# Transformer block: VectorE's order within a step, and the spacing of the last expert's work

**Profile.** How to read it: one execution, slowest core, us unless ns; L and a number is a source line. 1 busy time by engine, 2 the same in 40 slices (tenths; PEclk the granted TensorE clock), 3 DMA queues, 4 the chain that set the end, 5 groups by cost and what they waited for, 6 DMA issues and landing times.

```text
span 649.9 us, 11207 instructions
## 1 busy us (share of the span) xinstructions
PE 623.6 (96%) x3704; PEld 549.0 (84%) x3704; DVE 484.6 (75%) x906; ACT 421.2 (65%) x956; POOL 478.3 (74%) x396
## 2 busy tenths in 40 slices
PE   6899999999999999999999999999999999999986
PEld 6577888898989888898988989889888988889875
DVE  6668587886887768786778868877787867787665
ACT  4856786666767667666766667676666667666631
POOL 3585879777896868868697778968788686975642
PEclk9999999999999999999999999999999999999989
DMA  7320101002010111101111020100211000000001
GB/s 259 138 97 1 58 26 66 33 1 66 18 66 32 34 49 66 33 2 50 33 66 33 2 66 17 66 33 5 79 52 46 1 2 18 1 0 2 1 1 66
DMA packets 23192, 27.31 MB, mean 42 GB/s; under 512 B 1888, under 2 KB 16736, under 8 KB 23136
## 3 DMA queue, kind: packets, MB, share of 16 engines
q1 hardware_dynamic: 23136, 26.60, 12.1%
HBM read 25.55 MB, written 1.05 MB: 41 GB/s over the span
## 4 chain that ended last, share of the span: by engine, by line
PE 79%; DVE 8%; issue 5%; ACT 4%; POOL 1%; DMA 1%; SPq 0%; POOLq 0%; DVEq 0%; ACTq 0%
PE part_ps L519 12%; PE h_ps L615 12%; PE h_ps L617 11%; PE h_ps L616 11%; PE y_ps L642 6%; PE wo_ps L586 6%; PE h_ps L642 6%; PE o_ps L573 6%; PE s_ps L534 2%; PE s_ps L533 2%; PE s_ps L532 2%; PE pt_ps L559 2%; DVE unit_sb L1118 1%; DVE rot L1059 1%; DVE acc L1136 1%
## 5 line engine op out<-in xcount | busy, mean ns | idle before, releaser
L1118 DVE SCALAR_TENSOR_TENSOR unit_sb<-unit_sb,h_ps 128x512 f32<-128x512 f32 x128 | 87.6, 684 | 98.6 <-ACT unit_sb L833 98.6
L1272 POOL TENSOR_TENSOR h_lo<-unit_sb,h_hi 128x512 fp32r<-128x512 f32 x64 | 90.9, 1420 | 45.0 <-ACT h_hi L840 45.0
L840 ACT CAST h_hi<-unit_sb 128x512 fp32r<-128x512 f32 x128 | 79.7, 622 | 55.9 <-DVE unit_sb L1118 54.4
L615 PE MATMUL h_ps<-h_hi,w_hi 128*128 128x512 f32 x256 | 101.2, 396 | 2.5 <-POOL w_lo L1224 2.5
L1264 POOL TENSOR_TENSOR pt_lo<-pt,pt_hi 128x512 fp32r<-128x512 f32 (+1 forms) x62 | 79.7, 1285 | 30.2 <-ACT pt_hi L812 30.2
L803 ACT ACTIVATE st<-st,low 128x128 f32<-128x128 f32 x128 | 50.4, 396 | 78.4 <-DVE low L1049 78.4
L616 PE MATMUL h_ps<-h_lo,w_hi 128*128 128x512 f32 x256 | 100.2, 391 | 0.0
L617 PE MATMUL h_ps<-h_hi,w_lo 128*128 128x512 f32 x256 | 100.1, 391 | 0.0
L833 ACT ACTIVATE unit_sb<-h_ps 128x512 f32<-128x512 f32 x128 | 76.1, 595 | 36.5 <-PE h_ps L617 34.9
L1224 POOL TENSOR_TENSOR w_lo<-w_raw,w_hi 128x512 fp32r<-128x512 f32 x64 | 92.5, 1460 | 1.4 <-ACT w_hi L722 0.9
L1239 POOL TENSOR_TENSOR rot_sin<-swapped,sin_sb 128x512 f32<-128x512 f32 x48 | 62.7, 1307 | 39.5 <-ACT swapped L769 39.5
(11 more groups left out here) (157 smaller groups left out, 1909.0 us busy)
## 6 DMA issues: line engine op xcount, KB each, us to landing
w_raw<-in_L_ffn_w SPq DMA_DIRECT2D x16, 512.0 KB, 3.3
w_raw<-in_L_ffn_w SPq DMA_DIRECT2D x8, 1024.0 KB, 4.9
wa_raw<-in_L_attn_W_pack SPq DMA_DIRECT2D x16, 128.0 KB, 2.4
wa_raw<-in_L_attn_W_pack SPq DMA_DIRECT2D x8, 256.0 KB, 2.6
wo_raw<-in_L_attn_W_o SPq DMA_DIRECT2D x8, 256.0 KB, 2.6
acc<-in_L_attn_hidden SPq DMA_DIRECT2D x4, 256.0 KB, 3.4
out<-acc SPq DMA_DIRECT2D x8, 128.0 KB, 1.8
cos_sb<-in_cos SPq DMA_DIRECT2D x1, 512.0 KB, 5.6
```

The source lines that it names most:

```text
L615: nc.tensor.matmul(o, w_hi[:, k, cols], x_hi[:, k, toks], start=k == 0, stop=False)
L840: nc.scalar.copy(halves_of(layer)[0][:, c, :], unit_sb[:, c % 2, :]).then_inc(hhi_done, 1)
L1118: nc.vector.scalar_tensor_tensor(unit_sb[:, c % 2, :], unit_sb[:, c % 2, :], 1.0, h_ps[c % 2][:, :], ALU.add, ALU.mult).then_inc(silu_done, 1)
L1272: nc.gpsimd.tensor_tensor(lo[:, c, :], unit_sb[:, c % 2, :], hi[:, c, :].bitcast(F32), ALU.subtract).then_inc(hlo_done[0], 1)
```

**Timings so far.**

| what | value |
|---|---|
| time, median of 3 runs | 653.34 us (651.72 to 653.7) |
| profiled execution, own time | 652.58 us |
| its span | 649.9 us |
| TensorE matmul busy | 623.6 us (96%) |
| VectorE busy | 484.6 us (75%) |
| ScalarE busy | 421.2 us (65%) |
| GpSimd busy | 478.3 us (74%) |

**Computes.**

```python
xn = layernorm(x)                         # x: 1 x 1024 x 256
# attention: 16 query heads, 8 key/value heads of 128, window 128
qkv = xn @ W_pack
q, k = rope(q), rope(k)                   # x1*c - x2*s, x2*c + x1*s
k, v = causal_conv2(k, conv_k), causal_conv2(v, conv_v)
probs = softmax(where(mask, q @ k.T / sqrt(128), min))
attn = (probs @ v) @ W_o
# experts: 8, the best 4 of each token, inner size 512
h1 = silu(xn @ w1[e])
h2 = silu(h1 @ w2[e])
moe = sum_e gates[:, e] * (h2 @ w3[e])
out = x + attn + moe
```

**Patch.** In VectorE's step the cos product (`by_cos`) stands first, ahead of the high part, the accumulation and the low part of the attention output. From step 50 on a second plan of expert work, `thin_mixture`, is used: two pieces a step or one where there were four or two, through step 67, four steps after the last unit's own. The spare bank of steps 60 to 63 is no longer used. The last expert's w3 is split in steps 54 and 55 and not in 52 and 53.

```diff
+        THIN = 6 * TILES + 2
+        def thin_mixture(n):
+            quarter, second = divmod(n - THIN, 2)
+            e, half = EXPERTS - 1, quarter // 4
+            if quarter % 4 == 0 and quarter < 8:
+                return [("h", 1, e, half, 2 * second), None, ("h", 1, e, half, 2 * second + 1), None]
+            if quarter % 4 == 1 or quarter == 8:
+                tile = (quarter // 4 - 1) * (TILES // 2) + 2 * second
+                found = [(e, tile + t) if tile >= 0 else (e - 1, TILES + tile + t) for t in range(2)]
+                return [("y", *found[0]), None, ("y", *found[1]), None]
+            return [None, None, ("h", 2, e, half, 2 * (quarter % 4 - 2) + second), None]

         def mixture(g, i):
-            if is_number(g) and g == KV_HEADS - 1 and i >= 2:
-                tile = LAST_OUTPUTS.get(i)
-                return [None, None, tile and ("y", EXPERTS - 1, tile), None]
+            if TILES * g + i >= THIN:
+                return thin_mixture(TILES * g + i)
...
         def tiles_before(g, i):
-            if is_number(g) and g >= KV_HEADS - 1:
-                since = [piece for j in range(i) for piece in mixture(KV_HEADS - 1, j) if piece and piece[0] == "y"]
-                return UNITS if g == KV_HEADS else UNITS - TILES // 2 + len(since)
+            steps_before = range(THIN, TILES * g + i)
+            if steps_before:
+                thin = [piece for n in steps_before for piece in thin_mixture(n) if piece and piece[0] == "y"]
+                return TILES * (EXPERTS - 2) + TILES // 2 + len(thin)
...
         def drained(g, i):
-            return is_number(g) and TILES * g + i >= UNITS - TILES // 2
+            return False
...
-            for kind, ahead, k in REFILLS[i]:
+            for kind, ahead, k in REFILLS[i] + ([("w3", 1, i - 6)] if g == EXPERTS - 2 and i >= 6 else []):
                 n = g + ahead
                 first = 1 if kind in ("wa", "w1") else 0
+                if kind == "w3" and g == EXPERTS - 2 and i < 6:
+                    continue
...
             def add_gated(g, i, e, tile):
-                wait(dve, acc_done, TILES * g + i - 2)
+                wait(dve, acc_done, min(UNITS, TILES * g + i - 2))
...
             def step(g, i):                      # VectorE
+                pg, p = issued_before(g, i, 1)
+                rotated = part_exists(pg) and PARTS[p][0] != V_SLOT
+                if rotated:
+                    by_cos(pg, p)
                 _, i1, u1 = unit_at(g, i, -2)
                 if unit_exists(u1):
                     high_out(i1, u1)
...
                 if unit_exists(u1):
                     low_out(i1, u1)
-                pg, p = issued_before(g, i, 1)
-                rotated = part_exists(pg) and PARTS[p][0] != V_SLOT
-                if rotated:
-                    by_cos(pg, p)
```

More of the change, by code:

```diff
@@ L276, in unit_at @@
             return g + j // TILES, j % TILES, TILES * g + j
-        LAST_OUTPUTS = {step: TILES // 2 + n for n, step in enumerate((2, 3, 5, 6))}
+        THIN = 6 * TILES + 2
[9 more added lines that the diff above has]
+            return [None, None, ("h", 2, e, half, 2 * (quarter % 4 - 2) + second), None]
         def mixture(g, i):
```

**Effect.** Change in run time: +0.26%.

| | before | changed |
|---|---|---|
| time, median (11 runs each) | 653.19 us | 654.82 us |
| lowest to highest | 651.72 to 654.88 us | 653.97 to 656.48 us |
| ratio, changed to before | | 1.0026, 95% interval 1.0014 to 1.0039 |
| profiled execution: own time, span | 652.58, 649.9 us | 654.89, 653.0 us |

The changed kernel is 0.26% slower, where 647 us was forecast. The first view is the changed kernel's busy line on its page.

A forecast was written before the change was run, and what follows sets the result against it. TensorE's instruction stream was taken to bound the kernel, busy nearly without a gap up to about 610 us. 653.3 less 3 us (ahead of step 50) less 3.5 us (the end) gave about 647 us, range 641 to 652 us.

The forecast's parts named there:

- 3.5 us at the end: After step 50: TensorE ends near 636 instead of 647 us, less 3, 2 and 2.5 us given back, about 3.5 us gained.
- The cos product frees TensorE sooner: VectorE's step: the product ends some 1.2 us sooner; of 7.1 us of TensorE waits, 3 us gained ahead of step 50.
- TensorE's full-speed work behind step 49: From step 50 (about 540 us) TensorE has some 96 us of full-speed work, so could end near 636 us.
- The same matmuls spread through step 67 fill the gaps: Between 610 and 650 us TensorE is busy 29.4 of 40 us; spreading fills this, less 2 us for new small waits.
- the rival: Thin steps without the spare bank: TensorE gaps of 0.7 us in 14 steps, clock falling, near 658 us; slower 0.06.
- The stores begin behind the last output: Span's end: all eight stores follow the last expert output, near 5.3 us with the last addition against 2.9, giving back 2.5.
- The exposed chain at the end: Between last hidden chunk and its outputs: tanh, silu, high part, low part exposed, giving back 3 us of the 11.
- The strongest way to slower: Without the spare bank, thin steps wait for unfold and the probabilities' high and low parts; near 658 us, slower 0.06.

**Why the prediction was wrong.**

The forecast was 647 us, a gain of 3 us ahead of step 50 and of 3.5 us at the end. Measured: 654.82 us against 653.19 us. The change has two parts: VectorE's cos product, which frees the bank part_ps for TensorE's next projection, moves to the head of its step, and from step 50 on the last expert's work is spread over thinner steps that end with step 67. The main cause of the miss is this new spacing. With the cos product moved and the old spacing kept, the kernel took 646.68 us against 653.26 us; with the new spacing and the cos product where it was, 662.75 us. By the medians the spacing costs 9.5 us alone, and on top of the moved product it turns a ratio of 0.9916 into 1.0026, 7 us. Of these 7 us, 4.2 us came back when each output was stored as soon as it was complete (0.9962), 1.9 us when the one layer-2 unit of a thin step went to its head (0.9997), nothing clear of noise when the last expert's w2 splits were spread (1.0022), and 5.9 us with all three (0.9935).

In the profiled executions the span grew by 3.1 us: the stretch up to the end of step 10 took 0.5 us more, steps 11 to 49 took 4.9 us less, TensorE's matmuls behind step 49 took 3.6 us more, and the stretch behind the last matmul 4.0 us more.

**The cos product frees TensorE sooner: right, and the term was too small.** 3 us were forecast ahead of step 50; with the move alone it is 4.8 us from the end of step 10 to that of step 49, and the time fell by 6.6 us by the medians (5.5 us by the ratio). The reason given for taking less than the 7.1 us of waits, that some would pass to ScalarE's copies or come back elsewhere, did not come about: with the move alone TensorE waits for the product 1.0 us in the whole span, and no other wait grew at the end.

**TensorE's full-speed work behind step 49 is about 96 us: right.** With the move alone it is 104.3 us to the last matmul less 7.5 us of waits, 96.8 us.

**The same matmuls spread through step 67 fill the gaps, at 2 us of new small waits: this step failed.** From the end of step 49 to its last matmul TensorE needed 106.9 us before and needs 110.5 us now, where 101 us were forecast. The gaps of the last units did shrink (the waits of steps 58 to 65 fell from 7.5 to 2.7 us), but steps 50 to 57, which had 0.9 us of waits, have 5.9 us, so 8.7 us stand in steps 50 to 65 and 2.1 us behind them. Counted against the kernel with the move alone, in the profiled executions, from the end of step 49:

| us | cos moved alone | both parts |
|---|---|---|
| TensorE waits, up to its last matmul | 7.5 | 10.8 |
| TensorE running | 96.8 | 99.7 |
| behind the last matmul | 2.9 | 6.8 |
| sum | 107.3 | 117.3 |

The 10 us between the sums are more than the 7 us by the times, since the profiled execution of the kernel with the move alone was its fastest, 3.2 us below its median.

The waits have causes that runs showed. Halving the expert work shortens TensorE's part of a step (9.5 to 6.5 us in step 51) but not what the other engines must do in it. Step 51 had all four w2 splits of the last expert: 5.96 us in a row on GpSimd for the low parts and 2.17 us in a row on ScalarE for the high parts. TensorE then waited 2.8 us in step 52, 1.7 us of it for the cos product, which was late because VectorE had been idle for 1.2 us behind ScalarE, and 1.1 us for the probabilities' low part, which was late on GpSimd. With the splits spread these waits fell to 0.5 us, and 1.7 us came up in step 54 with a spell at half clock behind it, so the time stayed (ratio 1.0022).

In steps 54 to 57 the one layer-2 unit stood behind the projection. With the unit at the head of the step, the waits of these four steps fell from 2.7 to 0.1 us and the steps from 30.4 to 25.2 us. Step 55 of the changed kernel shows what made the cos product of step 56 late (start us, us; GpSimd, then VectorE):

```profile
574.90 1.30 POOL L1285 TENSOR_TENSOR h_lo<-unit_sb,h_hi 128x512 fp32r<-128x512 f32 x1 [3.47 <-ACT h_hi L853]
...
576.73 1.30 POOL L1252 TENSOR_TENSOR rot_sin<-swapped,sin_sb 128x512 f32<-128x512 f32 x1
```
```profile
578.06 1.76 DVE L1091 TENSOR_TENSOR rot<-rot,rot_sin 128x512 f32<-128x512 f32 x1 [0.77 <-POOL rot_sin L1252]
579.75 0.41 DVE L1062 TENSOR_REDUCE low<-st 128x2 f32<-128x256 f32 x1
...
581.85 0.68 DVE L1131 SCALAR_TENSOR_TENSOR unit_sb<-unit_sb,h_ps 128x512 f32<-128x512 f32 x1
...
583.05 0.68 DVE L1072 TENSOR_TENSOR rot<-part_ps,cos_sb 128x512 f32<-128x512 f32 x1
```

The low part of the layer-2 unit of the step before (574.90) stands ahead of the sine product on GpSimd, VectorE's turn waits 0.77 us for that product and then takes 1.76 us beside GpSimd's work, and the row minimum, silu and cos product (583.05) follow; TensorE waits 1.92 us for the last of them. With the unit first, the stretch from the start of the projection to the row minimum was 1.7 us instead of 4.7 us, the turn taking 0.68 us and waiting for nothing, while the rest up to the end of the cos product was no shorter (4.4 us against 4.0 us). The whole round from one projection to the end of the cos product took 8.7 us and then 6.1 us, where TensorE has 6.5 us of work in such a step. How much of the gain is the earlier sine product and how much the turn without GpSimd beside it, no run separates.

**The lower clock was in the rival, not in the sum.** Of the 2.9 us by which TensorE runs longer, 1.6 us are step 56: it took 10.25 us in the changed kernel and 8.66 us in the kernel with earlier stores, with the same 1.92 us of waits, because in the first the matmuls behind the wait started every 0.43 us. Of the other 1.3 us about 1 us goes with the number of waits, 12 against 6 behind step 49: the last matmul ahead of a wait runs to its end, some 0.16 us longer than the time after which the next one starts where there is no wait.

**The stores begin behind the last output: right, the term too small.** 5.3 us against 2.9 us were forecast from the start of the last addition to the span's end; it is 6.8 us, so the term is 3.9 us and not 2.5. With each output stored as soon as it is complete this stretch was 2.9 us, and the time fell to a ratio of 0.9962.

**The exposed chain at the end (3 us): near.** TensorE waits 2.1 us between the last hidden unit and its outputs.

The strongest way to slower named the right kind of loss, waits for the small pieces with the clock falling behind them, but for want of the spare bank, as 0.7 us in each of 14 steps and at a chance of 0.06. In the trace they are few and large: 2.8, 1.9 and 1.4 us in steps 52, 56 and 58. The chain that it named, the low part of the probabilities, has 2.7 us of the 8.7; the cos product has 3.9 us, which the first part of the forecast took to be out of the way. The spare bank is given up together with the new spacing, and no run keeps one without the other; in steps 60 to 63, where it was used, the changed kernel waits 1.3 us. With three things put right together (layer-2 unit first, w2 splits spread, outputs stored early) the kernel took 648.21 us against 651.80 us, ratio 0.9935, no better than the old spacing with the cos product moved. So even with these three put right the new spacing gives nothing: the waits up to the attention's end are still 6.8 us, now 3.6 us of them for the low part of the values. Whether a spacing with fewer thin steps would pay was not tried.

**What to carry to other kernels.**

Before spreading work of the bounding engine more thinly, add up what each other engine has in every single step that gets shorter, the periodic jobs (weight splits, stores) above all; GpSimd's average busy share of 73 to 74% says nothing about a step in which it has 6 us in a row, and ScalarE's 64 to 65% nothing about 2.2 us in a row at the wrong place. Then look where in the step the remaining piece stands on every engine, for its small operations push back those that the bounding engine waits for. A product that only frees a buffer for the bounding engine belongs at the head of its own engine's step: putting it ahead of three short operations was worth 0.8%.

**What the runs showed of the hardware.**

**The same wait is followed by a spell at half clock in one execution and not in another.** Here is TensorE in step 56 of the changed kernel:

```profile
583.88 0.47 PE L532 MATMUL part_ps<-xn_hi,wa_hi 128*128 128x512 f32 x1 [1.92 <-DVE rot L1072]
584.19 0.39 PE L532 MATMUL part_ps<-xn_lo,wa_hi 128*128 128x512 f32 x1
...
585.64 0.63 PE L628 MATMUL h_ps<-h_hi,w_hi 128*128 128x512 f32 x1
586.07 0.63 PE L629 MATMUL h_ps<-h_lo,w_hi 128*128 128x512 f32 x1
```

The starts are 0.43 us apart (1.2 GHz) from 1.3 us behind the wait on up to 588.2 us, 0.23 us apart (2.4 GHz) otherwise; in the kernel with early stores they are 0.23 us apart behind the same wait of 1.92 us, and the step took 8.66 us instead of 10.25. Likewise the wait of 1.9 us in step 58 was followed by it in the kernel before (the step took 8.15 us, granted clock 0.92 and 0.91 in the windows of 610 to 630 us) and not in the kernel with the cos product moved (6.62 us, granted clock 1.00 there). The times differ along with it: three executions of the kernel with the unit first, the splits spread and the early stores took 646.1, 648.3 and 650.8 us with mean granted clocks of 0.997, 0.992 and 0.987. Only the first of them has a trace, and the start of the span ran at the lower clock for a part that differs from execution to execution, so how much of this spread comes from the waits is not shown. The Trainium skill, "TensorE: Matmul & The Clock Gate", section "What's actually happening", says that "the default state is throttled, and activity releases the throttle"; these traces agree in that behind step 49 every spell at half clock up to the last matmul came behind a wait of 1.7 us or more.

**VectorE slows down beside GpSimd where both of its inputs are in SBUF.** The turn on VectorE, two SBUF inputs of 128x512 each:

```profile
L1091 DVE TENSOR_TENSOR rot<-rot,rot_sin x32: 680/1427/1764, 30.1 to 586.2; 128x512 f32<-128x512 f32 x32
```

In the kernel before, one of these turns (at 593.7 us) had no GpSimd work beside it and took 0.68 us; the longest took 1.76 us with GpSimd at work throughout, as at 578.06 us above. Who starts first seems to matter: the 0.68 us of this row is a turn at 30.07 us beside which a split began 0.04 us later, while each turn of 1.75 us or more began up to 0.1 us behind a GpSimd operation. The cos product, whose one input is in PSUM, took 0.67 to 0.69 us everywhere in the kernel before. The Trainium skill, "GPSIMD Engine Reference", section 1 "Specifications", states that GpSimd's SBUF interfaces are shared with VectorE and that instructions of VectorE with two SBUF inputs contend for them; the trace agrees.
